# Four buffers in place of two for the scaled outputs of the experts

### Which function is being tuned?

```python
x = x + tanh(g_xattn) * xattn(layernorm(x), ctx_2048)      # 8 x 100 tokens, 256 wide
x = x + tanh(g_ffn) * ffn(layernorm(x))

# ffn: 64 experts, each of them with at most C = 150 of the tokens, top 6 per token
buf = zeros((E, C, D)).at[se, pos_c].add(x[st])            # rows dispatched to their expert
g = einsum('ecd,efd->ecf', buf, w_gate)                    # D = 256, F = 176
u = einsum('ecd,efd->ecf', buf, w_up)
eo = einsum('ecf,edf->ecd', silu(g) * u, w_down)
gathered = eo[se, pos_c] * (sw * valid)[:, None]           # scaled by the token's weight
y = zeros_like(x).at[st].add(gathered)                     # and added up per token
return y + shared_swiglu(x)
```

### What does the change do?

The tile `eo` gets four buffers in place of two. Expert e writes and reads buffer e mod 4, and ScalarE waits, ahead of overwriting a buffer, for the adds of expert e-4 and no longer for those of e-2. GpSimd's wait for the adds of e-2 stays, as do the two sums and the order of the instructions on every engine.

```diff
-        eo = sb(ffn, "eo", [SP_, 2, SC, D])
+        NO = 4
+        eo = sb(ffn, "eo", [SP_, NO, SC, D])
...
                 for h in range(SC):
                     nc.gpsimd.indirect_dma_start(moe_sum[k % 2][:, :], bass.IndirectOffsetOnAxis(ap=xe[:, k, h, D:D + 1].bitcast(U32), axis=0),
-                                                 eo[:, k % 2, h, :], None, compute_op=ALU.add).then_inc(s_add[k % 2], 16)
+                                                 eo[:, k % NO, h, :], None, compute_op=ALU.add).then_inc(s_add[k % 2], 16)
...
                 for h in range(SC):
-                    ins = nc.scalar.activation(eo[:, k2, h], (ps[0:SP_, 2], yps[0:SP_])[k2][:, h * D:(h + 1) * D], ACT.Copy,
+                    ins = nc.scalar.activation(eo[:, k % NO, h], (ps[0:SP_, 2], yps[0:SP_])[k2][:, h * D:(h + 1) * D], ACT.Copy,
                                                scale=xe[:, k, h, D + 1 + k:D + 2 + k])
...
-                        expert_out(e - 2, (k - 2) % UN, None if first and k < 4 else 16 * SC * (i * (UN // 2) + k // 2 - 1))
+                        expert_out(e - 2, (k - 2) % UN, None if first and k < 2 + NO else 16 * SC * (i * (UN // 2) + k // 2 - NO // 2))
...
-                expert_out(e, e % UN, 16 * SC * (E // 2 - 1))
+                expert_out(e, e % UN, 16 * SC * (E // 2 - NO // 2))
```

### What does the profiler show before the change?

How to read it: one execution, slowest core, us unless ns; L and a number is a source line. 1 busy time by engine, 2 the same in 40 slices (tenths; PEclk the granted TensorE clock), 3 DMA queues, 4 the chain that set the end, 5 groups by cost and what they waited for, 6 DMA issues and landing times.

```text
span 1497.5 us, 29005 instructions
## 1 busy us (share of the span) xinstructions
PE 1384.4 (92%) x10976; PEld 1098.4 (73%) x11072; DVE 868.0 (58%) x1660; ACT 613.7 (41%) x1204; POOL 450.0 (30%) x389
## 2 busy tenths in 40 slices
PE   7999999999999999999999999999999978788772
PEld 6677677787777778677687777767777778788772
DVE  5656646637674664666646656664563655655552
ACT  4444424424333342343324333432332466666661
POOL 4610005014001501320141024010201377767774
PEclk8999999999999999999999999999999989988986
DMA  7599202002000200110011012000003577878764
GB/s 238 155 266 78 80 4 86 1 24 72 15 1 22 76 14 22 45 46 1 22 45 45 5 32 83 1 22 4 23 1 104 136 183 186 192 185 186 185 150 91
DMA packets 115896, 116.99 MB, mean 78 GB/s; under 512 B 39038, under 2 KB 96058, under 8 KB 115786
## 3 DMA queue, kind: packets, MB, share of 16 engines
q1 hardware_dynamic: 99209, 97.90, 25.2%
q0 software_dynamic: 15696, 16.74, 7.0%
q10 hardware_dynamic: 880, 0.82, 0.2%
HBM read 82.79 MB, written 32.62 MB: 77 GB/s over the span
## 4 chain that ended last, share of the span: by engine, by line
PE 68%; DMA 10%; issue 9%; DVE 4%; ACT 4%; POOL 4%; POOLq 0%; DVEq 0%; SPq 0%; ACTq 0%
PE ps L1080 57%; PE ps L1181 9%; DMA moe_sum<-eo,xe 8%; POOL moe_sum L609 3%; ACT probs L680 2%; PE ps L1165 1%; ACT eo L739 1%; PE ps L1105 1%; DVE part_max L933 1%; DMA w_raw<-in_wk_t 1%; DVE pt_lo L810 1%; DVE q_lo L810 0%; ACT pt_hi L631 0%; POOL xn_rows L555 0%; DMA back<-moe_sum 0%
## 5 line engine op out<-in xcount | busy, mean ns | idle before, releaser
L631 ACT ACTIVATE pt_hi<-ps 121x512 f16<-121x512 f32 (+1 forms) x312 | 170.7, 579 | 521.1 <-PE ps L1181 520.8
L1080 PE MATMUL ps<-pt_hi,c_hi 121*128 121x256 f16 (+1 forms) x1152 | 320.1, 278 | 1.6 <-DVE ut_lo L957 1.6
L1080 PE MATMUL ps<-pt_hi,c_lo 121*128 121x256 f16 (+1 forms) x1152 | 319.5, 277 | 0.0
L1080 PE MATMUL ps<-pt_lo,c_hi 121*128 121x256 bf16 (+1 forms) x1152 | 319.3, 277 | 0.0
L609 POOL DMA_INDIRECT moe_sum<-eo,xe x128 | 212.2, 1658 | 93.5 <-ACT eo L739 54.3
L1080 PE MATMUL ps<-ct_hi,q_hi 128*128 128x512 f16 (+3 forms) x624 | 229.0, 367 | 7.3 <-ACT probs L680 4.2
L810 DVE TENSOR_TENSOR pt_lo<-ps,pt_hi 121x512 bf16<-121x512 f32 (+1 forms) x312 | 198.9, 664 | 60.8 <-ACT pt_hi L631 59.2
L1080 PE MATMUL ps<-ct_hi,q_lo 128*128 128x512 f16 (+3 forms) x624 | 227.9, 365 | 5.1
L933 DVE TENSOR_REDUCE part_max<-ps 128x1 f32<-128x1024 f32 (+1 forms) x104 | 127.2, 1223 | 132.3 <-PE ps L1080 130.8
L1080 PE MATMUL ps<-ct_lo,q_hi 128*128 128x512 bf16 (+2 forms) x528 | 191.8, 363 | 0.0
L555 POOL DMA_INDIRECT xn_rows<-row,scat_u x48 | 49.0, 1022 | 470.8 <-DVE scat_u L908 401.2
(11 more groups left out here) (163 smaller groups left out, 2490.7 us busy)
## 6 DMA issues: line engine op xcount, KB each, us to landing
wgu<-in_egu_t SPq DMA_DIRECT2D x64, 352.0 KB
raw<-in_ctx_cols SPq DMA_DIRECT2D x32, 361.0 KB
wd<-in_ed_t SPq DMA_DIRECT2D x64, 176.0 KB
raw<-in_ctx_rows SPq DMA_DIRECT2D x40, 242.0 KB
xe<-xn_rows SPq DMA_DIRECT2D x64, 150.6 KB, 2.3
xn_rows<-row SPq DMA_DIRECT2D x1, 9600.0 KB
xn_rows<-row SPq DMA_DIRECT2D x1, 2400.0 KB
n_hi<-in_wv_t SPq DMA_DIRECT2D x2, 1024.0 KB, 7.5
```

Source lines behind the costliest of these rows:

```text
L631: nc.scalar.activation(dst, src, ACT.Copy, scale=scale).then_inc(s_hi, 1)
L1080: ins = nc.tensor.matmul(dst, l, r, start=first and n == 0, stop=last and n == len(steps) - 1)
```

### How fast was the old version?

| | before |
|---|---|
| device time, median of 3 runs (lowest to highest) | 1498.29 us (1496.05 to 1503.37) |
| span of the profiled execution | 1497.5 us |
| PE, DVE, ACT, POOL busy, whole span | 92%, 58%, 41%, 30% |
| share of the adds into the sums in the chain of waits | 8% DMA, 3% POOL |
| 1340 to 1370 us: PE, ACT, POOL busy | 24.47, 18.97, 19.97 of 30 us |
| the same stretch: DMA share, granted TensorE clock | 0.77, 0.83 |
| busy time of the 128 add issues on POOL | 212.2 us, mean 1658 ns |

### What did the forecast say?

The prediction took the expert stage as bound by the loop through one sum; about 0.9 us saved per round, less a third of a microsecond, left about 0.6 us in 31 rounds, 19 us, hence 1479 us, range 1467 to 1491.

### Faster or slower?

Run time went down by 1.7%.

The kernel takes 1473.70 us (median of 4 runs, 1470.56 to 1477.10) against 1499.57 us (1496.05 to 1503.37, 4 runs) before. The ratio is 0.983, with a 95% interval of 0.9804 to 0.9855, so it is 25.9 us faster. The profiled execution took 1470.56 us, with a span of 1468.9 us.

A forecast was written before the change was run, and what follows sets the result against it.

The forecast's parts named there:

- the loop through one sum: Expert stage: two adds issued, the second lands, ScalarE overwrites the buffer, GpSimd issues the next adds; claimed to bound the stage.
- 0.9 us per round saved between landing and issue: From landing to GpSimd's next issue: 1.76 us shrinks to waking alone, 0.77 to 0.85 us, saving about 0.9 us.
- How many rounds gain: Expert stage: 20 us gained if GpSimd's 22 waits for ScalarE count, 28 us if all 31 rounds gain.
- A third of a microsecond per round taken off for a longer flight: Flight of the adds: shorter rounds load the DMA rings more, so a third of a microsecond less gain per round.
- GpSimd's floor of 7.85 us: GpSimd's own work per round: three issues of 1.47 us, one of 2.24, four gaps of 0.30; room for little over 0.9.
- The way to a slower kernel: Weight loads bunch up ahead of the adds; flight grows 1.2 us per round, costing 9 us, 1507 us; slower: chance 0.06.

### Why was the prediction right?

The prediction was 1479 us, 1467 to 1491, faster; the kernel went from 1499.57 to 1473.70 us.

The main cause of the gain is that ScalarE's two copies left the loop that bounds the expert stage. That loop goes from the landing of the adds of one expert to the issue of the next adds into the same sum, and on to their landing. Before, 1.77 us passed from the landing to the next issue, after, 0.81 us, 0.96 less, where the profile's chain of waits shows it. In the mean of all 31 rounds, in the sum that bounds the round, this time fell from 1.84 to 0.91 us while the flight of the adds (from the start of the second issue to the landing) stayed at 5.31 and 5.36 us, and the round of two experts went from 9.11 to 8.15 us. Three measurements show the cause. With four buffers and the old wait for the adds of e-2 kept, the kernel took 1500.94 us, as before. With that wait moved behind the copies, so that ScalarE still stalled for landings (58.4 us, before 93.1) but the copies were out of the loop, it took 1468.36 us. With the copies made twice, the kernel with two buffers lost 13.3 us and the one with four 4.9 us, within its noise.

Point by point:

- **What bounds the stage, and what stays in the loop.** The prediction named the loop through one sum, and said that the landing stays in it since GpSimd still waits for the adds of e-2. Both hold: GpSimd now waits 26.4 us for landings, and in 27 of 31 rounds its next issue comes within 0.9 us of one. The Trainium skill, page "DMA: Bandwidth & Descriptors", section "Rules for kernel authors", gives the reason for that wait, that a write landing between an accumulating DMA's read and its write is lost; no run here shows it.
- **0.9 us per round saved between landing and issue.** Right: 0.96 us by the chain, and 0.93 us in the mean of all 31 rounds.
- **How many rounds gain.** The prediction gave 20 us for the 22 waits in which the profile names ScalarE as the releaser, 28 us for all 31 rounds, and went on with 31. That was the right choice: the last issue came 30.1 us earlier in the profiled executions, and the medians differ by 25.9 us. In the kernel before, 27 landings were followed by the next issue after 1.7 to 1.8 us, more than the 22 waits; some of those that the profile puts under "issue" are the same loop under another name.
- **A third of a microsecond per round taken off for a longer flight.** This term was too large. It took 10 us off the gain; without it the same sum gives 1470 us, and with it it was 5 us too high. The DMA share rose from 0.79 to 0.88, but the mean flight of the adds that bound the round went from 5.31 to 5.36 us, 0.05 us more. Between the kernel before and that with four buffers and the old wait, which take the same time, it differs by 0.23 us. The prediction read its 5.15 to 5.79 us from two flights; over the stage before, they go from 3.3 to 7.6 us.
- **GpSimd's floor of 7.85 us.** Against a round of 9.3 us it left room for 1.45 us, and it took the issue of 2.24 us for a given. It was lengthened by VectorE's subtraction of the low part of the weights, and after the change the engines met less often in that phase (why is not shown): 5 issues over 2.0 us in place of 24, and 200.9 in place of 212.2 us in all. So the floor fell to 200.9 / 32 + 4 x 0.30 = 7.48 us a round. This counted for little by itself: with the subtraction left out and two buffers kept, the issues lost 13.5 us and the kernel only 4.2 us, and between two and four buffers without the subtraction there were still 27.2 us.
- **The way to a slower kernel.** Weight loads did move: ScalarE now waits 55.7 us for weights. The chain of waits also passes through weight loads now, with 10.5% of it from 1185 to 1480 us. But the adds were hardly held up: behind the first one, GpSimd waited 0.6 us in all for ScalarE, and the flight grew by 0.05 us and not by 1.2. In place of the 9 us lost the kernel won 25.9.

What stays open is where the time goes that shorter issues save: without the subtraction and with two buffers, the issues lost 13.5 us, 10.2 us came back as idle time of GpSimd, and neither the flight (5.32 us) nor the time from landing to next issue (1.85 us) fell. Open too is whether the kernel with the wait behind the copies is truly faster than the changed one (1468.36 against 1473.70 us), as their intervals overlap.

### What carries over to other kernels?

When two buffers are freed by a transfer and refilled by an engine, look at who else waits for that same transfer: if the next transfer may not start ahead of it either, the refill sits in series with it, and more buffers win the refill and no more. Count the rounds of such a loop by its number of iterations, and not by the waits that the profile attributes to one releaser. Before taking an instruction's duration as a floor, look at what runs on the neighbouring engine in the same moment, and before counting on shorter instructions, ask whether their engine will only wait longer.

### What was unexpected of the hardware?

- Where VectorE's subtraction of two SBUF tiles into a third (128x704) and an indirect DMA issue on GpSimd started within 0.02 us of each other, one of them gave way, at very different prices: 21 times the issue took 2.23 to 2.25 us in place of 1.47 and the subtraction its 0.88 us, four times the issue took 1.47 us and the subtraction 0.90 to 0.91 us. The lengthened issues are too long by the time to 0.10 to 0.13 us ahead of the end of the subtraction beside them, in 40 of 40 cases before the change.
- A subtraction that began 0.39 us after an issue (88x512, at 1342.73 against 1342.34) left it at 1.47 us. The one of 128x300 with one input in PSUM at 1346.63, just ahead of an issue at 1346.66, left that at 1.47 us too.
- GpSimd needed 0.77 us from its released wait to the next issue (1341.57 to 1342.34 in the kernel before), against 0.30 us where nothing had to be waited for; ScalarE, from the landing at 1340.57 to its copy at 1340.66, needed 0.09 us.
- With a DMA share of 0.88 in place of 0.79, the flight of the adds that bound the round was 5.36 us in the mean in place of 5.31.
